# An order of its own for the first head pair's scores, maxima and values

## The diff under test

The list is no longer laid out from one string a pair with extra jobs beside it, but from one string for all eight pairs. In it S is a score, A a values step, D and G a group of max jobs (two or one of them), T a turn, O an output; small letters are the other jobs. Only the first pair's stretch is in a new order; a line below the diff sets it beside the old one. ScalarE's and VectorE's extra operations, which hung on step numbers, become entries of the list; some of VectorE's choice of experts moves by a group or so in the fifth pair.

```diff
-LOOP = "SDSGASSDASDSAGSSDASDSAGSSDASDSAGADSSTO"
-LAST_LOOP = "SSASSAO" + "SSA" * (SPP - 2)
+ORDER = ("DSGSSDSADSSGASDSADAGSDSSDvSAGSSDADTGSDSA"
+         "SDSGAuSSDASDSAGSSDAuSDSAGSSDASDSAGADuSSTO"
+         "SDSGASSDAuSDSAGSSDASDSAGSSDASDSAGADSSTO"
+         "SDSGASSDASDSAGSSDASDSAGSSDAlSDSAGADSSTOd"
+         "SgDSGAdSSxDxAdSxDxSAxGdSSxDxAdSxDxSAGSSDASDSAGADSSTOm"
+         "SDSGASSDASDSAGSSDASDSAGSSDASDSAGADSSTO"
+         "SDSGASSDASDSAGSSDASDSAGSSDASSAASSTrOe"
+         "SSAeSSAOeSSASSAySSAySSAyzSSASSAAO")
...
-    group()
-    for p in range(NP0):
-        for token in LOOP if p < NP0 - 1 else LAST_LOOP:
...
-                if p == 0 and exps in (1, 3):
-                    group()
...
+    for token in ORDER:
+        if token == "S":
+            loop.append(("scores", nth("S")))
+        elif token == "A":
+            loop.append(("values", nth("A")))
+        elif token in "DG":
+            for of in groups.pop(0):
+                job(*of)
...
```

More of the change, by code:

```diff
@@ L121, in group, with nth @@
                 job(*of)
-    exps = steps = 0
+    seen = {token: 0 for token in "SAuxdeytor"}
+    def nth(token):
+        seen[token] += 1
+        return seen[token] - 1
     job("turn", 0, 0)
-    group()
-    for p in range(NP0):
-        for token in LOOP if p < NP0 - 1 else LAST_LOOP:
[L128 to L133, removed]
-                if p == 0 and exps in (1, 3):
-                    group()
[L136 to L152, removed]
+    for token in ORDER:
[6 more added lines that the diff above has]
+                job(*of)
+        elif token == "T":
+            job("turn", nth("t") + 1, 0)
+        elif token == "O":
+            job("out", nth("o"), 0)
+        elif token == "v":
+            job("u", -1, 0)
+        elif token == "u":
+            job("u", nth("u"), 0)
+        elif token == "l":
+            job("logits", 0, 0)
+        elif token == "m":
+            job("combT", 0, 0)
+        elif token == "e":
+            job("moe", nth("e"), 0)
+        elif token == "y":
+            job("y", nth("y"), 0)
+        elif token == "x":
+            loop.append(("choice", nth("x")))
+        elif token == "d":
+            loop.append(("decay", nth("d")))
+        else:
+            loop.append(({"g": "gexp", "r": "recurrence", "z": "early"}[token], 0))
+    assert not groups and seen["S"] == KPS * NSTEP and seen["A"] == NSTEP and seen["o"] == NP0
     return jobs, pre, loop
@@ L476, in rows_of @@
             return slice(n, n + STRIDE * (PAIR - 1) + 1, STRIDE)
[L477 to L480, removed]
         LEFT_AT = 6
@@ L537, in layer0_sync @@
                     load_k(p, slice(0, S), part, k_loaded[p])
-            sp.wait_ge(ring_copied, drains(job_index("u", NC - 1)))
+            sp.wait_ge(ring_copied, NC + 1)
             for g in range(2):
@@ L674, in layer0_gpsimd @@
             pool.tensor_scalar(D_diag[:, :], ident[:, :], D_col[:, 0:1], None, ALU.mult).then_inc(signs_done, 1)
-            pool.wait_ge(ring_copied, drains(job_index("u", NC - 1)))
+            pool.wait_ge(ring_copied, NC + 1)
             pool.wait_ge(swapped, 2 * 16)
@@ L807, in exponential @@
                 s = e // KPS
[L808 to L812, removed]
                 act.wait_ge(scores_ready, e + 1)
@@ L816, in exponential, with scale_decay, gate_exponentials @@
                 act.activation(probs[:, e % NPROBS, :, :], exp_ps[e % 2], ACT.Exp, scale=SC0).then_inc(probs_ready, 1)
-                if e == KPS * GEXP_AT:
-                    act.wait_ge(gexp_in, 1)
-                    act.activation(gates[:, :, :], logits[:, :, :], ACT.Exp).then_inc(gexp_done, 1)
+            def scale_decay(k):
+                act.wait_ge(keep_loaded, 16)
+                cols = cols_of(k if k < NC else -1)
+                act.activation(decay[:, cols], decay[:, cols], ACT.Identity, scale=r_col[:, 0:1]).then_inc(decay_done, 1)
+            def gate_exponentials():
+                act.wait_ge(gexp_in, 1)
+                act.activation(gates[:, :, :], logits[:, :, :], ACT.Exp).then_inc(gexp_done, 1)
             for what, n in LOOP_ORDER:
@@ L830, in layer0_scalar @@
                         drain_out(n // SPP)
-                elif JOBS[n][0] == "u":
+                elif what == "decay":
+                    scale_decay(n)
+                elif what == "gexp":
+                    gate_exponentials()
+                elif what == "job" and JOBS[n][0] == "u":
                     drain_u(n)
-                elif JOBS[n][0] == "turn":
+                elif what == "job" and JOBS[n][0] == "turn":
                     copy_rows(n)
@@ L980, in fill_ring @@
                 elif kind == "u":
-                    if p < 0:
-                        pe.wait_ge(rec_loaded, 3 * 16)
+                    pe.wait_ge(rec_loaded, 3 * 16)
                     mm = pe.matmul(ring(j)[:, 0:GLOB if p < 0 else CH], BT[:, :], xT[:, cols_of(p)], start=True, stop=True)
@@ L1063, in layer0_tensor @@
                     values(n)
-                else:
+                elif what == "job":
                     fill_ring(n)
@@ L1245, in scan, with drain_job @@
                                            state[:, S - 1:S] if n == 1 else 0.0, ALU.mult, ALU.add).then_inc(scan_done, 1)
[L1247 to L1254, removed]
+            def drain_job(j):
+                kind, p, at = JOBS[j]
                 if j == 0 or drained_by(j) == "act":
-                    continue
+                    return
                 if kind in ("scan", "turn", "turn_left", "y", "logits", "combT", "moe"):
@@ L1278, in layer0_vector @@
                     dve.tensor_copy(qop[0:SHIFT, p, 0:LEFT], ring(j)[0:SHIFT, 0:LEFT]).then_inc(ring_drained, 1)
-                    if p == NP0 - 1:
-                        scan()
                 elif kind == "logits":
@@ L1298, in layer0_vector @@
                     dve.tensor_copy(y_sb[:, p, :], ring(j)[:, 0:D]).then_inc(ring_drained, 1)
[L1299 to L1304, removed]
                 else:
@@ L1316, in layer0_vector @@
                     dve.wait_ge(ring_drained, drains(j))
+            for j in range(PRE):
+                drain_job(j)
+            for what, n in LOOP_ORDER:
+                if what == "job":
+                    drain_job(n)
+                elif what == "choice":
+                    if n < CHOICES:
+                        choose_experts(n)
+                    else:
+                        apply_choice()
+                elif what == "recurrence":
+                    scan()
+                elif what == "early":
+                    dve.wait_ge(ring_drained, max(drains(job_index(kind, QT - 1)) for kind in ("moe", "y")))
+                    z_part(slice(0, EARLY), 0)
+                    dve.wait_ge(xres_loaded, 4 * 16)
+                    x1_part(slice(0, EARLY), 0)
             z_part(slice(EARLY, D), 1)
```

## The computation

```python
xn = _layernorm(x)                                   # x: (1, 2048, 128)
s = recurrence(xn)                                   # diagonal complex scan over the sequence
# attention of 16 heads of 8, no mask
attn = jnp.einsum('bqhd,bkhd->bhqk', q, k) / jnp.sqrt(8)
attn = jax.nn.softmax(attn, axis=-1)
attn_out = jnp.einsum('bhqk,bkhd->bqhd', attn, v).reshape(B, S, D)
# plus a mixture of 8 experts, the best 2 of each token
x = x + s * _silu(attn_out + moe_out)
# ... then a second layer: windowed attention of 16 heads of 64, and an MLP
```

## Baseline

| | us |
|---|---|
| time, median of 3 runs | 256.98 (256.43 to 257.76) |
| profiled execution, its own time | 256.26 |
| its span, slowest core (core 2) | 254.4 |
| spans of the cores 0 to 7 | 252.6, 247.9, 254.4, 252.8, 252.1, 254.1, 254.2, 248.4 |
| granted TensorE clock of the cores 0 to 7 | 0.950, 0.984, 0.938, 0.950, 0.958, 0.938, 0.938, 0.978 |
| busy on core 2: TensorE, VectorE, ScalarE, GpSimd | 224.1, 171.6, 150.6, 104.5 |
| first pair's stage, first max job to the second pair's first score, core 2 | 44.7 to 73.5 |

### Its profile

The page is one execution under the profiler, slowest core; times in us unless marked ns, Lnnn a source line. Parts: engine busy times, 40 slices in busy tenths (PEclk is TensorE's granted clock), DMA queues, the critical chain, the costliest instruction groups (busy, mean ns, idle before and its releaser), DMA issues.

```text
span 254.4 us, 5006 instructions; the slowest of 8 cores (247.9 to 254.4 us)
## 1 busy us (share of the span) xinstructions
PE 224.1 (88%) x1791; PEld 106.5 (42%) x1791; DVE 171.6 (67%) x450; ACT 150.6 (59%) x291; POOL 104.5 (41%) x174
## 2 busy tenths in 40 slices
PE   6499758787799999999889999999987979999994
PEld 6264323111132242424323343285456546555683
DVE  3987554845467968999899999591266325686632
ACT  4357356433458588796986869734643476656620
POOL 5148888999999100796000046011000014233420
PEclk9859999855579999999999999999999999999999
DMA  5942566652000006998000620000000000000000
GB/s 133 186 55 45 115 141 115 106 88 37 0 3 0 0 4 153 255 229 265 16 3 2 143 107 3 0 5 0 3 0 3 0 0 0 0 3 1 4 0 21
DMA packets 11926, 14.26 MB, mean 56 GB/s; under 512 B 2573, under 2 KB 10302, under 8 KB 11390
## 3 DMA queue, kind: packets, MB, share of 16 engines
q1 hardware_dynamic: 10546, 13.05, 23.3%
q10 hardware_dynamic: 1356, 0.90, 1.3%
HBM read 8.21 MB, written 0.40 MB: 34 GB/s over the span
## 4 chain that ended last, share of the span: by engine, by line
PE 69%; ACT 11%; DVE 11%; issue 5%; DMA 3%; SPq 0%; DVEq 0%; ACTq 0%
PE ps L1033 14%; PE ps L1021 8%; PE ps L888 7%; ACT probs L816 6%; PE ps L1511 4%; DVE tile_max L1164 3%; PE ps L884 3%; PE ps L1484 3%; PE ps L1495 3%; PE ps L968 3%; DMA x_sb<-x_in 3%; PE ps L999 2%; PE ps L1459 2%; PE ps L922 2%; PE ps L983 2%
## 5 line engine op out<-in xcount | busy, mean ns | idle before, releaser
L816 ACT ACTIVATE probs<-ps 128x656 f32<-128x656 f32 x128 | 85.2, 720 | 38.9 <-PE ps L1021 38.6
L1164 DVE TENSOR_REDUCE tile_max<-ps 128x1 f32<-128x512 f32 x140 | 88.7, 685 | 17.3 <-PE ps L888 11.5
L1033 PE MATMUL ps<-probs,arena 128*9 128x328 f32 x512 | 50.8, 470 | 4.9 <-ACT probs L816 4.9
L1021 PE MATMUL ps<-qop,arena 64*128 64x328 bf16 x256 | 37.5, 322 | 3.3 <-ACT probs L816 1.4
L1426 POOL TENSOR_TENSOR rot_x<-rot_x,rinv 128x408 f32<-128x408 f32 x16 | 13.9, 867 | 57.5 <-DVE rinv L1652 57.4
L888 PE MATMUL ps<-arena,qop 64*128 64x512 bf16 x128 | 26.3, 406 | 5.4 <-DVE tile_max L1164 2.3
L1021 PEld LDWEIGHTS ps<-qop,arena 64*128 64x128 bf16 x256 | 11.1, 96 | 32.4 <-ACT probs L816 21.5
L1582 ACT ACTIVATE rot_x<-rot_x,nmax 128x204 f32<-128x204 f32 x32 | 14.7, 459 | 13.1 <-DVE nmax L1646 13.1
L687 POOL TENSOR_TENSOR partsK<-partsK,xqT 128x1024 f32<-128x1024 f32 x3 | 7.0, 2365 | 31.3 <-DMA partsK<-gate_rows 31.3
L1033 PEld LDWEIGHTS ps<-probs,arena 128*9 128x9 f32 x512 | 7.8, 89 | 24.3 <-ACT probs L816 12.8
L1646 DVE CUSTOM_DVE_ANT_0 rot_x<-ps,masks 128x204 f32<-128x204 f32 x32 | 10.6, 368 | 5.9 <-PE ps L1484 4.8
(11 more groups left out here) (214 smaller groups left out, 375.8 us busy)
## 6 DMA issues: line engine op xcount, KB each, us to landing
arena<-partsK SPq DMA_DIRECT2D x42, 64.0 KB, 2.4
wqkv_sb<-wqkv_in SPq DMA_DIRECT2D x1, 1536.0 KB, 12.3
partsK<-gate_rows SPq DMA_DIRECT2D x1, 1536.0 KB, 9.5
w_in<-rot_x SPq DMA_DIRECT2D x2, 528.0 KB, 5.5
x_sb<-keep_in SPq DMA_DIRECT2D x1, 1056.0 KB, 10.2
x_sb<-x_in SPq DMA_DIRECT2D x4, 256.0 KB, 6.9
arena<-ones SPq DMA_DIRECT2D x2, 512.0 KB, 11.2
we_sb<-we_in SPq DMA_DIRECT2D x1, 512.0 KB
```

Of the source, the lines that this page charges most:

```text
L816: act.activation(probs[:, e % NPROBS, :, :], exp_ps[e % 2], ACT.Exp, scale=SC0).then_inc(probs_ready, 1)
L1021: mm = pe.matmul(exp_ps[e % 2][:, g, :], kop[rows, p, P * kt:P * (kt + 1)], qop[rows, p, :], start=True, stop=True)
L1033: mm = pe.matmul(av_ps[32 * j:32 * j + SUM, :], vst[:, KPS * kk + i, 2 * p + g, :], probs[:, (2 * s + i) % NPROBS, g, :], start=(kk == 0), ...
L1164: dve.tensor_reduce(to, ring(j), AX.X, ALU.max).then_inc(ring_drained, 1)
```

## Timing with the edit

The kernel now needs 3.9% less time.

| | before | after |
|---|---|---|
| time, median, us | 256.71 (256.18 to 257.76) | 246.76 (246.16 to 247.13) |
| ratio | | 0.9605 (95%: 0.9568 to 0.9643) |
| profiled execution, its own time, us | 256.26 | 246.73 |
| its span, slowest core, us | 254.4 (core 2) | 244.9 (core 7) |
| spans of all cores, us | 247.9 to 254.4 | 242.7 to 244.9 |

The account below looks back on a forecast made before the run. It took waits between engines in the first pair's stage, and the slowest core's halved clock there, as the bound; 8 us saved, all carried to the end, gave 257.0 - 8 = 249.0 us, range 245.5 to 253.8.

Parts of the forecast that it names:

- one common sum: First pair's stage: one group between scores and values trailing about a step, together forecast to take 8 us off the kernel.
- waits between engines bound the old stage: First head pair's stage: no single engine bounds it; values stood 1.06 us behind exponentials, VectorE 1.00 us behind groups.
- VectorE's 16.5 us would be the floor: First pair's stage at full clock: VectorE's busy time of 16.5 us becomes the lower limit after the change.
- with fill and the turn I take about 19 us: First pair's stage after the change at full clock: about 19 us, against core 1's 22.4 us.
- the 3.4 us of the prediction: First pair's stage at full clock: the forecast gain over core 1's 22.4 us, with about 19 us after.
- let the values follow their scores at once: Old first-pair order as the prediction read it: TensorE issues two scores, then at once their values, which wait for ScalarE.
- 6.5 us for a halved clock on the slowest core: First pair's stage before: core 2 at half clock took 28.9 us against core 1's 22.4, a 6.5 us difference.
- shorter halved stretches but not none: First pair's stage on the slowest core: denser TensorE work shortens half-clock stretches without ending them; gain 8 us.
- All carried to the end: From the first pair's stage to the kernel's end: the whole 8 us gain is kept, as core 1's lead is.
- the 8 us of the prediction: Whole kernel: the forecast gain from the first pair's stage on the slowest core, 257.0 to 249.0 us.
- about 10 at most: First pair's stage on core 2: if the denser order also keeps the clock up, 28.9 falls to 19 us.
- The rival: First pair's stage: TensorE stalls 1 to 2 us at the turn, half clock from first score: 257.5 us; chance slower 0.06.

## Review

### Why the prediction was right, and where its terms were mis-sized

The change put one group of maxima between the first pair's scores, and let the product with the values trail its scores by about a step. The prediction said 249.0 us, 8 us less than before; measured were 246.76 against 256.71, 9.95 less.

**The main cause.** TensorE no longer stands ahead of each values step until ScalarE has exponentiated the scores issued just before. At full clock these waits stood ahead of six of the first pair's seven values steps, five of them 1.06 us long, 5.8 us in all; meanwhile VectorE ran out of maxima. With the values moved one place later and nothing else, the kernel took 248.93 us, 8.1 us less than the 257.0 of before beside it (ratio 0.9612, 0.941 to 0.9815). With the groups spread and the values left right behind their scores it took 257.0 us, no gain. Both together take 246.76 us. The about 2.2 us between this and late values alone lie within the interval of the latter. As far as the cores' spans show, they go mostly with the clock: cores with the same mean clock (0.976 or 0.977) took 243.4 us on average with late values alone and 243.2 with the whole change. The prediction gave the two moves one common sum; the runs give nearly all of the gain in waits to the second.

**The bound of the stage.** The prediction held that waits between engines bound the old stage, and that VectorE's 16.5 us would be the floor of the new one. That was right, and the floor was nearly reached: 16.9 us with VectorE busy 15.7. The term that was mis-sized is "with fill and the turn I take about 19 us". It allowed 2.5 us over VectorE's work for gaps; the stage took 1.2 us over it, 17 reductions ran without one, and TensorE's stall at the turn, for which part of the 2.5 us was meant, was 0.5 us ahead of its products and 0.8 ahead of their weight load. At full clock the two orders differ by 5.7 us from the first pair's turn to the third's (40.13 against 34.45), not by the 3.4 us of the prediction. In one point it read the old order too simply: it let the values follow their scores at once, where in four of seven steps a group of maxima stood between, too short to cover the wait.

**The clock.** The prediction counted 6.5 us for a halved clock on the slowest core, and expected shorter halved stretches but not none. In the changed kernel's profile there were none in this stage on any core. That the halved clock hangs on TensorE's gaps was shown by the old order with products that nobody reads put into them: all the old waits were kept, and the clock stayed at 1.00 on all eight cores through the stage. With about half as many such products the kernel gained 3.4 us net, with 1.0 us for the products and their waits for banks, and about 1.6 us lost later; together about 6.0, against the 6.4 us between a halved and a full core.

Two kinds of gap have a part in it. On the slowest core of before the clock fell from 2.4 to 1.2 GHz at 48 us, behind two waits for a free bank of 1.00 and 0.72 us, in the groups that open the stage, and ahead of any wait for the exponentials. With late values alone it still fell there, behind a stretch in which TensorE was busy 2.29 of 4 us, but it was back between 53 and 57 us instead of at 72 to 73. With the groups spread too, TensorE is busy 3.5 of 4 us in that stretch, and the clock does not fall. This points to the waits for banks as what brought on the first fall, though no run changed them alone; the waits for the exponentials went with a clock that stayed down, and on three cores with a fall at 57, 60 and 63 us, on one of them the second. Two cores of eight kept the full clock with the same gaps, so gaps alone do not decide it.

The Trainium skill, "TensorE: Matmul & The Clock Gate", section "A second HAM failure mode: psum-queue depth-cycling", tells of a kernel whose TensorE idles briefly and often between groups of matmuls, and whose clock for that swings between its two levels. This case's trace agrees in part: the gaps ahead of single products were 0.4 to 1.1 us, and six of eight cores fell. But only one of them swung, at half clock from 50 to 53 us, at full to 60 and at half to 70; the slowest stayed down, with a granted clock of 0.53 over 25.4 us, and two kept 1.00.

**"All carried to the end" was wrong.** This step of the prediction failed. Seven of eight cores show a new halved stretch at the start of the second layer, in which six products take 3.36 to 4.43 us instead of 2.74, 4.43 on the slowest core. So 1.7 us were given back on the slowest core. That the 8 us of the prediction came near is partly luck, as two errors went against each other: 12.1 us were gained in the stage, where it allowed about 10 at most, 1.7 were given back, 1.1 went by a later start of the core that is now slowest, and 0.2 were gained elsewhere. That makes the 9.5 us between the spans. What brings on this dip is open. In the profiles it stands on 7 of 8 cores of the changed kernel, on 5 with late values alone, on 3 and 5 with the full number and half the number of products in the gaps, on 1 with spread groups alone, and on none before or with the old first pair put back; TensorE's gaps just ahead of it are the same before and after (0.9 and 0.6 us). An earlier arrival or a clock that had not been low in the stage does not explain it: the two full-clock cores of before began these products at 191.6 and 192.0 us without a dip, and three cores of the old order with the full number of such products began them at 194.1 to 195.2 us with one.

**The rival.** A stall at the turn of 1 to 2 us and a clock halved from the first score on were to give 257.5 us. The stall was at most 0.8 us and the clock never fell there. The rest of the change, the experts' choice a group earlier among it, is worth nothing measurable: with the old first-pair order put back alone the kernel took 256.2 us, ratio 0.9983 (0.9963 to 1.0004).

### What to carry to other kernels

When one engine's in-order list has a consumer right behind its producers, with a round trip through a second engine between them, move the consumer back by a step before anything else; spreading other work over the list gained nothing measurable while that wait stood. Then look at the granted clock of the stage, core by core: on the slowest core here, gaps of about 1 us cost as much through the clock (6.4 us) as the change saved at full clock (5.7 us). Look at what stood just ahead of the fall, too: here it was not the wait that cost most. And read the clock again in the stages behind, since a dip can appear there that was not there before.

### What the runs showed of the hardware that was not expected

- With the same list and the same program, cores of one run were at full or half clock in the same stage: before, two cores of eight kept 1.00 (spans 247.9 and 248.4 us) while six fell at points between 48 and 64 us (252.1 to 254.4 us). The kernel's time is that of the unluckiest core; in the profile after, no core fell in this stage, and all were within 2.2 us of each other.
- A halved clock ended sooner on most cores once TensorE had no gaps at half speed: with late values it was back between 53 and 57 us on all eight, where the old order, with gaps of 0.4 to 0.8 us at half clock, stayed at 0.50 until 72 to 73 us on three of the four cores that fell first. The fourth, core 0, was back at 53 us with the old order too, and fell again at 60 us; what set it apart is open.
- The projection at the start of the second layer took 2.74 us on all eight cores before and 2.74 to 4.43 us after, though nothing in its stage was changed and TensorE's gaps ahead of it were the same (0.9 and 0.6 us).
